# A two-layer gated cross-attention kernel: spectral products and idle matmuls moved, a weight load issued ahead of a bias load, half of an exponential split by head

## The chip, the cores and the metric

The kernel runs on one core of one Trainium2 chip. Every time is in microseconds of device time of one execution (us), unless a row says ns. A core has five engines that run their own instruction queues side by side and meet only at semaphores: TensorE (PE in the rows; PEld is its weight load), VectorE (DVE), ScalarE (ACT), GpSimd (POOL) and SyncE (SP, which here only issues transfers). One `nc.tensor.matmul` on 32-bit floats stands in the trace as two MATMUL instructions.

## The reference, cut to what matters

```python
# x: 2 x 1024 tokens of 256; ctx: 2 x 77 keys; 16 heads of 16; 8 experts, hidden size 1024
x = x + tanh(g_xattn[0]) * attention_0(layernorm(x), ctx, ctx, bias[2,16,1024,77], causal)
x = x + tanh(g_ffn[0])   * experts(layernorm(x))      # argmax gate, relu(x w1[e] + b1[e]) w2[e] + b2[e]
x = x + tanh(g_xattn[1]) * attention_1(layernorm(x), ctx, ctx)
x = x + tanh(g_ffn[1])   * spectral(layernorm(x))     # real(ifft(fft(x) @ (w_real + i w_imag))) + bias
```

The last step is linear in x, so the kernel builds one 256x256 matrix for it (`m_sb`): two pairs of products of the sparse spectral weights with cosine and sine matrices (the real part `arT` and the imaginary part `aiT`), and then M from those two and again the cosine and sine matrices.

## The kernel before, in words

The 2048 tokens are 16 tiles of 128. The kernel has five stages, one after the other on TensorE; the other engines follow it through semaphores.

**Attention 0.** A tile is worked on in two units of 8 heads each, so there are 32 units. A unit is: scores (TensorE, L521), plus bias into `s_sb` (DVE, L1124), maximum over the keys of each head (DVE, L1132, semaphore `maxed`), the maximum subtracted (POOL, L915, semaphore `subbed`), exp of all 616 columns in one instruction (ACT, L759, `exp_done`), five transposes (TensorE, L545), their copy to `pt_sb` (ACT, L703, `pt_ev`), and the product with the values (TensorE, L577). `attend` writes these steps for each engine with lags, `step(j, k)` being one unit's place. Each tile then has its division, output projection (L534, L563), residual, second layer norm (DVE, POOL) and gate logits (L589, L555, and DVE L1084 in `leave`). Four calls of `spectral` (L459) stand in the last steps of TensorE's `attend(0)`, from step UNITS + 3 on; they fill the two banks of `score_ps`, and ACT copies these to `arT` and `aiT`, which use the buffers `xn_sb` and `qT_sb`.

**Routing.** DVE turns the logits into expert numbers, slots and row lists, with three pieces of TensorE work in between: counts (L616, L617) and row lists (L633, which wait for DVE's `hots_made`). TensorE's queue has M (L625, `m_done`) between them, then `prepare(1)`: the context transposed (L422), copied by ACT, and the keys of layer 1 (L433). After the row lists come the values of layer 1 (L447) and 24 products with the identity that nobody reads (`keep_warm(24)`, L645). POOL gathers tokens by row list into `xn_sb` (L850) and waits for `m_done` before its first gather, because `arT` lies there.

**Experts.** 23 tiles, `expert_turns`. In turn t, TensorE does `hidden(t + 1)` (L667), transposes the tokens of tile t + 2 (L653) and does `outputs(t)` (L678). `w1_sb` has two buffers for the 1 MB weights w1 of a tile's expert. SP's queue is one order written by hand: in turn t the w1 of tile t + 2, which waits until `hidden(t)` has freed the buffer (`h_done`), then the row b2 of tile t + 2, which waits for `y_ev`, DVE's addition (L1311) behind `outputs(t)`:

```python
def load_w1_tile(t, parity):
    wait(sp, h_done, 2 * (t - 1))
def load_b2(t, parity):
    wait(sp, y_ev, t - 1)
```

SP runs in order: the w1 of tile t + 3 is issued behind the b2 of tile t + 2, and so behind `outputs(t)` and its addition, though `hidden(t + 1)`, which frees its buffer, stands ahead of `outputs(t)` on TensorE.

**Before attention 1.** A second `keep_warm(24)`. The experts' results go to DRAM (POOL, L856), come back to `y_all` (SP, L398), are added to x, and the first tiles are normed (DVE, L1007) before TensorE's first transposes (L471).

**Attention 1** has the same steps; its maximum is subtracted by DVE, and M is used in L555.

Of the kernel before, what the change touches and what calls it, by code (L numbers as in the profile page):

```python
# [5 lines left out]
ALU = mybir.AluOpType  # L6
# [54 lines left out]
def flamingo_kernel(nc, a, out):  # L61

    with ExitStack() as ctx:
# [79 lines left out]
        Y0 = NJ // 2 * PAIR - NT * D  # L143
        y_all = wide[:, Y0:Y0 + NT * D].rearrange("p (b j d) -> p b j d", b=B, d=D)
# [20 lines left out]
        arT = xn_sb[:, :, :]  # L165
        aiT = qT_sb[:, :, :, :].rearrange("p b c n -> p b (c n)")
# [121 lines left out]
        def _(sp):  # L288
# [87 lines left out]

            def turn(t, parity):
                load_w1_tile(t + 2, parity)
                load_b2(t + 2, parity)
# [31 lines left out]
        def _(pe):  # L411
            def prepare(l):

                s = L[l]
                wk = wkT if l == 0 else wk1
                pe.wait_ge(ctx_in if l == 0 else ctx1_in, 16)
                if l == 1:
                    pe.wait_ge(ar_ev, 2)
# [5 lines left out]
                t.then_inc(s["ctx_T"], 1)  # L424
                pe.wait_ge(s["ctx_ev"], 1)
                if l == 0:
                    pe.wait_ge(wT_ev, 1)
                else:
                    pe.wait_ge(l1w_in, 16 * 2)
                    pe.wait_ge(m_done, 1)  # L430
# [21 lines left out]
            def spectral(part, oc):  # L452
# [4 lines left out]
                for w, f in (one, two):  # L457
                    for ic in range(DC):
                        i = nc.tensor.matmul(score_ps[:, part, oc * D:(oc + 1) * D], w[:, ic, oc * P:(oc + 1) * P],  # L459
# [4 lines left out]
            def attend(l):  # L464
# [37 lines left out]
                def step(j, k):  # L502
                    if l == 0 and isinstance(j, int) and 0 <= 4 * j + k - UNITS - 3 < 2 * DC:
                        spectral((4 * j + k - UNITS - 3) // DC, (4 * j + k - UNITS - 3) % DC)
# [35 lines left out]
                    if unit_on(j, k, LAG_T):  # L540
                        k2 = (k - LAG_T) % 4
                        pe.wait_ge(s["exp_done"], 4 * j + k - LAG_T + 1)
                        wait(pe, s["pt_ev"], 4 * j + k - LAG_T)
                        for w in range(NW):
# [66 lines left out]
            prepare(0)  # L611
# [6 lines left out]
                             start=True, stop=True).then_inc(route_done, 1)  # L618
            pe.wait_ge(L[0]["pt_ev"], UNITS)
            pe.wait_ge(ar_ev, 2)  # L620
            for oc in range(DC):
                n = 0
                for w, f in ((arT, dft[0]), (aiT, dft[2])):
                    for ic in range(DC):
                        i = nc.tensor.matmul(pt_ps[:, 0, oc * D:(oc + 1) * D], w[:, ic, oc * P:(oc + 1) * P],  # L625
                                             f[:, ic, :], start=(n == 0), stop=(n == 2 * DC - 1))
                        n += 1
            i.then_inc(m_done, 1)
            prepare(1)
# [766 lines left out]
```

## Time and profile before

| | before |
|---|---|
| median of 3 runs | 560.76 us (560.62 to 561.93) |
| the profiled execution | 557.4 us |
| its span (first to last instruction) | 555.6 us |
| busy: PE, PEld | 495.3 us (89%), 437.7 us (79%) |
| busy: DVE, POOL, ACT | 296.1 us (53%), 219.7 us (40%), 202.2 us (36%) |
| chain that ended last: PE, DMA, DVE | 63%, 12%, 9% |
| of that chain, waits for w1 (`w_sb` in the rows) | 9% |

Busy shares are over the whole span, which has stages with different limits, so what a change in one stage is worth has to be read in that stage. The chain is followed back from the last instruction to what released it, step by step. A matmul's end is modelled, so a busy PE is not PE at its peak. `w_sb` in the rows is the memory of `w1_sb`.

### The profile page before, as it was taken

Reading aid. Unit: us, or ns where it says so; the run is one execution under the profiler, and the core shown is the slowest. Engines: PE = TensorE matmul, PEld = TensorE weight load, DVE = VectorE, ACT = ScalarE, POOL = GpSimd, SP = SyncE. Lnnn points to the kernel's source line nnn. Section 1 sums busy time; section 2 is a strip of 40 time slices with the busy share of each in tenths; the row PEclk is TensorE's granted clock in tenths of the full one; section 3 lists DMA queues with packets and bytes.
Section 4 is the critical chain, followed back from the end, with each engine's and each line's share of the span. In section 5 each row is a group of like instructions: output and inputs, shape, how many; then the busy total and the mean of one; then the engine's idle time right before and its main releaser. Section 6 shows DMA issues by size and latency. Waiting matters only on the chain.

```text
span 555.6 us, 10857 instructions
## 1 busy us (share of the span) xinstructions
PE 495.3 (89%) x3357; PEld 437.7 (79%) x3358; DVE 296.1 (53%) x687; ACT 202.2 (36%) x485; POOL 219.7 (40%) x302
## 2 busy tenths in 40 slices
PE   1879999999997999988988999998879999999984
PEld 1757888888776889987888988897769888889873
DVE  0567998898633804411212111211378988898744
ACT  2125556556421112211211221120147756656631
POOL 4399989989510102322222222211321433333222
PEclk9999999999978899999999999999959999999999
DMA  7999505044151235546545545650400000000001
GB/s 196 275 320 298 163 21 171 9 128 137 52 165 62 76 124 181 172 164 203 189 153 178 203 151 176 196 185 34 160 1 0 2 21 16 13 19 20 10 21 38
DMA packets 50809, 65.34 MB, mean 118 GB/s; under 512 B 4926, under 2 KB 42298, under 8 KB 50778
## 3 DMA queue, kind: packets, MB, share of 16 engines
q1 hardware_dynamic: 44954, 56.09, 32.0%
q0 software_dynamic: 2416, 6.43, 3.6%
q10 hardware_dynamic: 3408, 2.44, 1.4%
q8 instruction: 17, 0.28, 0.2%
q14 instruction: 14, 0.11, 0.1%
HBM read 57.73 MB, written 7.21 MB: 117 GB/s over the span
## 4 chain that ended last, share of the span: by engine, by line
PE 63%; DMA 12%; DVE 9%; issue 5%; SPq 3%; POOL 3%; ACT 3%; DVEq 1%; ACTq 0%; POOLq 0%
PE o_ps L678 9%; DMA w_sb<-in_L_ffn_w_dram 9%; PE o_ps L577 9%; PE pt_ps L667 8%; PE in_ps L478 5%; PE pt_ps L545 5%; PE out_ps L563 5%; PE out_ps L645 4%; PE out_ps L555 3%; PE score_ps L667 3%; PE score_ps L521 3%; DMA wide<-in_fside_Bx16xSxS_dram 2%; PE score_ps L517 2%; PE out_ps L534 2%; PE score_ps L459 2%
## 5 line engine op out<-in xcount | busy, mean ns | idle before, releaser
L678 PE MATMUL o_ps<-wide,hT 128*128 x368 | 83.3, 379 | 0.8 <-DVE ys_sb L1311 0.8
L577 PEld LDWEIGHTS o_ps<-vblk,pt_sb 124*128 124x128 f32 x640 | 79.5, 193 | 1.5
L577 PE MATMUL o_ps<-vblk,pt_sb 124*128 124x51 f32 x640 | 78.4, 270 | 0.0
L678 PEld LDWEIGHTS o_ps<-wide,hT 128*128 128x128 f32 x368 | 68.1, 190 | 9.5 <-issue 1.2
L759 ACT ACTIVATE s_sb<-s_sb 128x616 f32<-128x616 f32 x64 | 45.9, 717 | 42.4 <-POOL s_sb L915 40.3
L850 POOL DMA_INDIRECT xn_sb<-normed_x,row_u x23 | 22.4, 974 | 87.2 <-PE in_ps L653 69.3
L856 POOL DMA_INDIRECT expert_y<-ys_sb,row_u x23 | 23.3, 1011 | 84.9 <-DVE ys_sb L1311 84.9
L703 ACT ACTIVATE pt_sb<-pt_ps 124x640 f32<-124x640 f32 x64 | 44.6, 697 | 23.2 <-PE pt_ps L545 22.9
L667 PEld LDWEIGHTS pt_ps<-xnT_sb,w_sb 128*128 128x128 f32 x352 | 40.1, 192 | 14.7 <-DMA w_sb<-in_L_ffn_w_dram 13.4
L667 PE MATMUL pt_ps<-xnT_sb,w_sb 128*128 128x128 f32 x352 | 42.2, 278 | 10.5 <-DMA w_sb<-in_L_ffn_w_dram 9.9
L545 PE MATMUL pt_ps<-cst,s_sb 128*124 128x128 f32 x320 | 46.8, 278 | 1.8 <-ACT pt_sb L703 1.8
L667 PEld LDWEIGHTS score_ps<-xnT_sb,w_sb 128*128 128x128 f32 x384 | 44.2, 192 | 5.1 <-issue 4.1
L667 PE MATMUL score_ps<-xnT_sb,w_sb 128*128 128x128 f32 x384 | 45.3, 276 | 2.8 <-issue 2.2
L896 POOL TENSOR_TENSOR wide<-wide,rt_sb 128x616 f32<-128x616 f32 (+1 forms) x32 | 45.1, 1414 | 6.7 <-DMA wide<-in_fside_Bx16xSxS_dram 6.7
L864 POOL TENSOR_TENSOR po_ve<-po_mv,power 128x1 f32<-128x1 f32 x32 | 7.1, 221 | 98.0 <-DVE po_mv L1195 97.9
L703 ACT ACTIVATE xnT_sb<-in_ps 128x256 f32<-128x256 f32 x55 | 21.0, 383 | 62.8 <-PE in_ps L653 35.2
L545 PEld LDWEIGHTS pt_ps<-cst,s_sb 128*124 128x124 f32 x320 | 37.0, 141 | 8.7 <-issue 6.9
L1303 DVE TENSOR_SCALAR hT<-score_ps,b1T 128x128 f32<-128x128 f32 x48 | 13.5, 344 | 50.9 <-PE score_ps L667 50.9
L478 PE MATMUL in_ps<-xnT_sb,wq_sb 128*128 128x128 f32 x256 | 37.7, 294 | 2.5 <-ACT xnT_sb L703 2.2
L915 POOL TENSOR_TENSOR s_sb<-s_sb,mx_sb 128x616 f32<-128x616 f32 x32 | 39.6, 1237 | 1.0 <-DVE mx_sb L1132 1.0
L478 PEld LDWEIGHTS in_ps<-xnT_sb,wq_sb 128*128 128x128 f32 x256 | 33.7, 205 | 6.0 <-ACT xnT_sb L703 5.8
L828 ACT ACTIVATE hT<-pt_ps,b1T 128x128 f32<-128x128 f32 x44 | 12.6, 368 | 63.6 <-PE pt_ps L667 63.6
(168 smaller groups left out, 855.1 us busy)
## 6 DMA issues: line engine op xcount, KB each, us to landing
w_sb<-in_L_ffn_w_dram SPq DMA_DIRECT2D x23, 1024.0 KB, 6.2
wide<-in_fside_Bx16xSxS_dram SPq DMA_DIRECT2D x8, 1232.0 KB, 12.1
wide<-in_L_ffn_w_dram SPq DMA_DIRECT2D x8, 1024.0 KB, 7.0
wide<-expert_y SPq DMA_DIRECT2D x8, 256.0 KB, 3.9
out_dram<-x_sb SPq DMA_DIRECT2D x16, 128.0 KB, 1.9
b2t_sb<-in_L_ffn_b_dram SPq DMA_DIRECT2D x12, 128.0 KB, 2.9
b2s_sb<-in_L_ffn_b_dram SPq DMA_DIRECT2D x11, 128.0 KB, 2.9
x_sb<-in_x_dram SPq DMA_DIRECT2D x4, 256.0 KB, 8.9
```

The lines of the kernel that those rows point to most:

```text
L478: t = nc.tensor.matmul(in_ps[:, oc * P:(oc + 1) * P], wq_sb[:, ic, oc * P:(oc + 1) * P], xnT_sb[:, ic, :], start=(ic == 0), stop=(ic == DC ...
L545: t = nc.tensor.transpose(ptT(w), s_sb[:, k2, w * TW:(w + 1) * TW], ident)
L563: t = nc.tensor.matmul(out_ps[:, 0:D], oT_sb[:, b, ic, :], wo_sb[:, ic, :], start=(ic == 0), stop=(ic == DC - 1))
L577: t = nc.tensor.matmul(o_ps[:, b, at:at + WH * HV], pt_sb[0:TW, kv % 2, w * P:(w + 1) * P], vblk[0:TW, b, w, c, :, :].rearrange("p h e -> ...
L667: i = nc.tensor.matmul(h_ps[parity][:, f // 4, f % 4 * P:(f % 4 + 1) * P], w1_tile[parity][:, c, f * P:(f + 1) * P], xsT_sb[:, c, :], star ...
L678: i = nc.tensor.matmul(o_ps[:, 0, 0:D], hT_sb[parity][:, f, :], w2_sb[:, bass.ds(e * (FC * D) + f * D, D)], start=(f == 0), stop=(f == FC ...
L703: nc.scalar.activation(out_, in_, ACT.Copy).then_inc(s, 1)
L759: nc.scalar.activation(s_sb[:, kk, 0:UK], s_sb[:, kk, 0:UK], ACT.Exp).then_inc(s["exp_done"], 1)
L850: nc.gpsimd.indirect_dma_start(out=xs_sb[t % 2], out_offset=None, in_=xn_dram, in_offset=bass.IndirectOffsetOnAxis(row_u[:, 0, t:t + 1], 0 ...
L856: nc.gpsimd.indirect_dma_start(out=y_dram, out_offset=bass.IndirectOffsetOnAxis(row_u[:, 1, t:t + 1], 0), in_=y_sb[t % 2], in_offset=None) ...
L896: nc.gpsimd.tensor_tensor(v, v, pen[:, b, bass.ds(j, 1), :].to_broadcast([P, UH, KEYS]), ALU.add).then_inc(pen_done, 1)
L915: nc.gpsimd.tensor_tensor(v, v, mx_sb[:, k, :].unsqueeze(2).to_broadcast([P, UH, KEYS]), ALU.subtract).then_inc(subbed, 1)
```

## The change

- The four `spectral` calls leave the end of attention 0. They stand, all together and into `pt_ps`, between the transposes of the context and the keys in routing. `prepare(l)` is split in two for that (`turn_context`, `project_keys`). `arT` and `aiT` take the place of the spectral weights in `wide`.
- M leaves routing and stands behind the last expert tile. `y_all` moves to `w1_sb`, since its old place now holds M's inputs. POOL's gathers no longer wait for `m_done`.
- The first `keep_warm(24)` is dropped, the second becomes `keep_warm(10)`.
- SP loads w1 of tile 2 before turn 0, and in turn t w1 of tile t + 3 ahead of b2 of tile t + 2.
- In attention 0, DVE makes the negated maximum. ACT takes exp of heads 4 to 7 one by one, with that as bias, as soon as `maxed` allows; POOL adds it to heads 0 to 3 alone; ACT takes exp of these 308 columns after `subbed`.

```diff
-        y_all = wide[:, Y0:Y0 + NT * D].rearrange("p (b j d) -> p b j d", b=B, d=D)
+        y_all = w1_sb[:, 0:NT * D].rearrange("p (b j d) -> p b j d", b=B, d=D)
-        arT = xn_sb[:, :, :]
-        aiT = qT_sb[:, :, :, :].rearrange("p b c n -> p b (c n)")
+        arT, aiT = wfr, wfi
...
             load_b2(0, 0)
             load_b2(1, 1)
 
+            load_w1_tile(2, 0)
+
             def turn(t, parity):
-                load_w1_tile(t + 2, parity)
+                if not isinstance(t, int) or t + 3 < MT:
+                    load_w1_tile(t + 3, 1 - parity)
                 load_b2(t + 2, parity)
...
                 def step(j, k):
-                    if l == 0 and isinstance(j, int) and 0 <= 4 * j + k - UNITS - 3 < 2 * DC:
-                        spectral((4 * j + k - UNITS - 3) // DC, (4 * j + k - UNITS - 3) % DC)
...
+            turn_context(1)
             pe.wait_ge(L[0]["pt_ev"], UNITS)
-            pe.wait_ge(ar_ev, 2)
-            for oc in range(DC):
...
-            i.then_inc(m_done, 1)
-            prepare(1)
+            for part in range(2):
+                for oc in range(DC):
+                    spectral(part, oc)
+            project_keys(1)
             for t in range(NT):
...
             i.then_inc(route_done, 1)
+            pe.wait_ge(ar_ev, 2)
             prepare_values(1, 1)
-            pe.wait_ge(m_ready, 1)
             prepare_values(1, 0)
...
-            keep_warm(24)
...
             outputs(MT - 1, (MT - 1) % 2, expert(MT - 1))
-            keep_warm(24)
+            for oc in range(DC):
...
+            i.then_inc(m_done, 1)
+            keep_warm(10)
             attend(1)
...
-                        act.wait_ge(subbed if l == 0 else s["s_taken"], 4 * j + k)
-                        nc.scalar.activation(s_sb[:, kk, 0:UK], s_sb[:, kk, 0:UK], ACT.Exp).then_inc(s["exp_done"], 1)
+                        act.wait_ge(s["maxed"] if l == 0 else s["s_taken"], 4 * j + k)
+                        for h in range(QH if l == 0 else UH, UH):
+                            v = s_sb[:, kk, h * KEYS:(h + 1) * KEYS]
+                            nc.scalar.activation(v, v, ACT.Exp, bias=mx_sb[:, kk, h:h + 1])
+                        if l == 0:
+                            act.wait_ge(subbed, 4 * j + k)
+                        n = QK if l == 0 else UK
+                        nc.scalar.activation(s_sb[:, kk, 0:n], s_sb[:, kk, 0:n], ACT.Exp).then_inc(s["exp_done"], 1)
...
-                        v = s_sb[:, k, 0:UK].rearrange("p (h k) -> p h k", h=UH)
-                        nc.gpsimd.tensor_tensor(v, v, mx_sb[:, k, :].unsqueeze(2).to_broadcast([P, UH, KEYS]),
-                                                ALU.subtract).then_inc(subbed, 1)
+                        v = s_sb[:, k, 0:QK].rearrange("p (h k) -> p h k", h=QH)
+                        nc.gpsimd.tensor_tensor(v, v, mx_sb[:, k, 0:QH].unsqueeze(2).to_broadcast([P, QH, KEYS]),
+                                                ALU.add).then_inc(subbed, 1)
...
-            pool.wait_ge(m_done, 1)
...
-                                                AX_X, ALU.max).then_inc(s["maxed"], 1)
+                                                AX_X, ALU.max, negate=True).then_inc(s["maxed"], 1)
```

How the instructions stand on the engines, at three places. On TensorE, the end of attention 0 before, behind the last product with the values (x4 counts `nc.tensor.matmul` calls):

```order
L459 MATMUL score_ps<-wide 128x256 x4
L589 MATMUL out_ps<-cst,b2s_sb 128x128 x2
L459 MATMUL score_ps<-wide 128x256 x4
L534 MATMUL out_ps<-cst,on_sb 128x128 x2
L555 MATMUL out_ps<-gwT,rows 128x8 x2
L563 MATMUL out_ps<-wo_sb,oT_sb 128x256 x2
```

The same place on TensorE after the change, where lines 591, 534, 557 and 565 are what 589, 534, 555 and 563 were:

```order
L591 MATMUL out_ps<-cst,b2s_sb 128x128 x2
L534 MATMUL out_ps<-cst,on_sb 128x128 x2
L557 MATMUL out_ps<-gwT,rows 128x8 x2
L565 MATMUL out_ps<-wo_sb,oT_sb 128x256 x2
L591 MATMUL out_ps<-cst,b2t_sb 128x128 x2
```

The products with `wide` are gone from between the steps of the last tiles. On TensorE in routing before, from the second half of M to the first expert tile:

```order
L625 MATMUL pt_ps<-wide,xn_sb 128x256 x2
L625 MATMUL pt_ps<-wide,qT_sb 128x256 x2
L422 MATMUL score_ps<-cst,s_sb 128x77 x4
L433 MATMUL score_ps<-pt_sb,kv_sb 128x154 x4
L633 MATMUL o_ps<-hi_hot,lo_hot 128x46 x16
L447 MATMUL pt_ps<-kv_sb,pt_sb 124x96 x20
L645 MATMUL out_ps<-cst 128x256 x24
L653 MATMUL in_ps<-cst,xn_sb 128x128 x2
L667 MATMUL score_ps<-xnT_sb,w_sb 128x128 x16
```

The same stretch of TensorE's queue after the change, from the counts on:

```order
L619 MATMUL o_ps<-rt_sb,cst 128x128
L620 MATMUL o_ps<-rt_sb,cst 128x128
L420 MATMUL score_ps<-cst,s_sb 128x77 x4
L461 MATMUL pt_ps<-wide 128x256 x16
L435 MATMUL score_ps<-pt_sb,kv_sb 128x154 x4
L631 MATMUL o_ps<-hi_hot,lo_hot 128x46 x16
L449 MATMUL pt_ps<-kv_sb,pt_sb 124x96 x20
L649 MATMUL in_ps<-cst,xn_sb 128x128 x2
L663 MATMUL score_ps<-xnT_sb,w_sb 128x128 x16
```

M (8 calls) has gone from ahead of the row lists and the 16 spectral calls stand there in its place; nothing stands between the values and the first expert tile any more. On ACT, one unit of attention 0 before:

```order
L716 ACTIVATE qT_sb<-in_ps,cols 128x128 [waits scored_0,q_done_0]
L717 ACTIVATE qT_sb<-in_ps,cols 128x128
L759 ACTIVATE s_sb<-s_sb 128x616 [waits subbed]
L703 ACTIVATE pt_sb<-pt_ps 124x640 [waits pt_done_0]
L703 ACTIVATE xnT_sb<-in_ps 128x256 [waits q_done_0,xnT_done_0]
```

And the same unit on ACT after the change:

```order
L720 ACTIVATE qT_sb<-in_ps,cols 128x128 [waits scored_0,q_done_0]
L721 ACTIVATE qT_sb<-in_ps,cols 128x128
L761 ACTIVATE s_sb<-s_sb,mx_sb 128x77 [waits maxed_0]
L761 ACTIVATE s_sb<-s_sb,mx_sb 128x77 x3
L765 ACTIVATE s_sb<-s_sb 128x308 [waits subbed]
L707 ACTIVATE pt_sb<-pt_ps 124x640 [waits pt_done_0]
L707 ACTIVATE xnT_sb<-in_ps 128x256 [waits q_done_0,xnT_done_0]
```

Five instructions take the place of one, four of them behind `maxed` alone.

## Rows read from the trace of the kernel before

**Rows 1.** Attention 0: start:end, us, busy PE PEld DVE ACT POOL, clock, DMA, GB/s.

```profile
88.00:150.00 62.00, 61.53 (x465) 51.64 (x464) 51.94 (x103) 35.27 (x76) 51.91 (x63) 1.00 0.31 100
```

**Rows 2.** Chain that ended last (start us, us, what), one tile of attention 0.

```profile
107.78 1.05 PE o_ps L577 x10
...
115.77 1.05 PE o_ps L577 x10
```

**Rows 3.** Groups by form: busy us, mean ns of one | idle before it, released by.

```profile
L759 ACT ACTIVATE s_sb<-s_sb 128x616 f32<-128x616 f32 x64 | 45.9, 717 | 42.4 <-POOL s_sb L915 40.3 <-DVE s_sb L1137 1.6
...
L915 POOL TENSOR_TENSOR s_sb<-s_sb,mx_sb 128x616 f32<-128x616 f32 x32 | 39.6, 1237 | 1.0 <-DVE mx_sb L1132 1.0
...
L905 POOL TENSOR_TENSOR x_sb<-x_sb,rows 128x256 f32<-128x256 f32 x20 | 14.8, 744 | 0.0
...
L716 ACT ACTIVATE qT_sb<-in_ps,cols 128x128 f32<-128x128 f32 x32 | 11.6, 364 | 11.6 <-PE in_ps L478 11.6
```

**Rows 4.** The chain at the start of attention 0.

```profile
40.44 1.19 POOL s_sb L915
```

**Rows 5.** Timeline (start us, us, engine, line, what) of the end of attention 0.

```profile
159.72 1.86 PE L577 MATMUL o_ps<-vblk,pt_sb 124*128 124x51 f32 x10
...
161.37 3.74 PE L459 MATMUL score_ps<-wide 128*128 128x256 f32 x8
...
172.38 1.89 PE L459 MATMUL score_ps<-wide 128*128 128x256 f32 x8
...
176.46 0.17 DVE L1084 TENSOR_TENSOR logit<-out_ps,gb 128x8 f32<-128x8 f32 x1 [1.64 <-PE out_ps L555]
```

**Rows 6.** Timeline of the end of attention 1.

```profile
541.34 1.22 PE L577 MATMUL o_ps<-vblk,pt_sb 124*128 124x51 f32 x10
...
552.57 0.48 DVE L1089 SCALAR_TENSOR_TENSOR x_sb<-out_ps,tg,x_sb 128x256 f32<-128x256 f32 x1 [2.15 <-PE out_ps L555]
```

**Rows 7.** The chain through routing to the first expert tile.

```profile
179.84 5.59 PE pt_ps L625 x16
...
187.06 1.32 PE score_ps L433 x8
188.78 4.39 PE pt_ps L447 x40
193.17 10.39 PE out_ps L645 x48
204.34 3.84 PE score_ps L667 x32
```

**Rows 8.** A stretch of routing, columns as in rows 1.

```profile
178.60:184.00 5.40, 5.38 (x15) 4.48 (x16) 3.68 (x14) 0.00 (x0) 0.00 (x0) 0.50 0.00 0
```

**Rows 9.** Transfers issued from 190.0 to 190.7: count, KB, us from issue to landing.

```profile
w_sb<-in_L_ffn_w_dram SPq DMA_DIRECT2D x1, 1024.0 KB, 4.8
xn_sb<-normed_x,row_u POOLq DMA_INDIRECT x1, 5.0
```

**Rows 10.** Groups by form of `hidden`, even tiles and odd tiles.

```profile
L667 PE MATMUL score_ps<-xnT_sb,w_sb 128*128 128x128 f32 x384 | 45.3, 276 | 2.8 <-issue 2.2 <-ACT xnT_sb L703 0.6
...
L667 PE MATMUL pt_ps<-xnT_sb,w_sb 128*128 128x128 f32 x352 | 42.2, 278 | 10.5 <-DMA w_sb<-in_L_ffn_w_dram 9.9 <-ACT xnT_sb L703 0.5 <-issue 0.2
```

**Rows 11.** The chain through two expert tiles (SPq is SP's queue).

```profile
239.88 3.84 PE pt_ps L667 x32
...
248.29 0.34 SPq L362
...
249.54 7.04 DMA w_sb<-in_L_ffn_w_dram
...
256.62 3.84 PE pt_ps L667 x32
```

**Rows 12.** Timeline between the experts and attention 1.

```profile
397.00 0.41 DVE L1007 TENSOR_SCALAR xn_sb<-x_sb,in_mv,in_rs 128x256 f32<-128x256 f32 x1
...
398.92 0.38 PE L471 MATMUL in_ps<-cst,xn_sb 128*128 128x128 f32 x2
```

More of the change, by code:

```diff
@@ L424, in prepare, with project_keys @@
                 t.then_inc(s["ctx_T"], 1)
+            def project_keys(l):
+                s = L[l]
+                wk = wkT if l == 0 else wk1
                 pe.wait_ge(s["ctx_ev"], 1)
@@ L458, in spectral @@
                     for ic in range(DC):
-                        i = nc.tensor.matmul(score_ps[:, part, oc * D:(oc + 1) * D], w[:, ic, oc * P:(oc + 1) * P],
+                        i = nc.tensor.matmul(pt_ps[:, part, oc * D:(oc + 1) * D], w[:, ic, oc * P:(oc + 1) * P],
                                              f[:, ic, :], start=(n == 0), stop=(n == 2 * DC - 1))
@@ L543, in step @@
                         wait(pe, s["pt_ev"], 4 * j + k - LAG_T)
+                        if l == 1 and isinstance(j, int) and 4 * j + k == LAG_T:
+                            pe.wait_ge(m_ready, 1)
                         for w in range(NW):
@@ L610, in _ @@
             turn_weights(0, 2)
-            prepare(0)
+            turn_context(0)
+            project_keys(0)
             attend(0)
@@ L618, in _ @@
                              start=True, stop=True).then_inc(route_done, 1)
+            turn_context(1)
             pe.wait_ge(L[0]["pt_ev"], UNITS)
-            pe.wait_ge(ar_ev, 2)
-            for oc in range(DC):
[L622 to L627, printed above, removed]
-            i.then_inc(m_done, 1)
-            prepare(1)
+            for part in range(2):
+                for oc in range(DC):
+                    spectral(part, oc)
+            project_keys(1)
             for t in range(NT):
@@ L696, in _ @@
             outputs(MT - 1, (MT - 1) % 2, expert(MT - 1))
-            keep_warm(24)
+            for oc in range(DC):
+                n = 0
+                for w, f in ((arT, dft[0]), (aiT, dft[2])):
+                    for ic in range(DC):
+                        i = nc.tensor.matmul(pt_ps[:, 0, oc * D:(oc + 1) * D], w[:, ic, oc * P:(oc + 1) * P],
+                                             f[:, ic, :], start=(n == 0), stop=(n == 2 * DC - 1))
+                        n += 1
+            i.then_inc(m_done, 1)
+            keep_warm(10)
             attend(1)
@@ L736, in step @@
                 def step(j, k):
-                    if l == 0 and isinstance(j, int) and 4 * j + k == UNITS + 8:
-                        act.wait_ge(ar_done, 2 * DC)
-                        copy(arT.rearrange("p b n -> p (b n)"), score_ps[:, 0, :], ar_ev)
-                        copy(aiT.rearrange("p b n -> p (b n)"), score_ps[:, 1, :], ar_ev)
                     if k % 2 == 0:
@@ L810, in _ @@
             attend(0)
-            act.wait_ge(m_done, 1)
-            nc.scalar.activation(m_sb[:, :, :].rearrange("p c n -> p (c n)"), pt_ps[:, 0, :], ACT.Copy,
-                                 scale=1.0 / D).then_inc(m_ready, 1)
             keep_context(1)
+            act.wait_ge(ar_done, 2 * DC)
+            copy(arT.rearrange("p b n -> p (b n)"), pt_ps[:, 0, :], ar_ev)
+            copy(aiT.rearrange("p b n -> p (b n)"), pt_ps[:, 1, :], ar_ev)
             def keep_xs(t):
@@ L843, in _ @@
             expert_turns(act, turn)
+            act.wait_ge(m_done, 1)
+            nc.scalar.activation(m_sb[:, :, :].rearrange("p c n -> p (c n)"), pt_ps[:, 0, :], ACT.Copy,
+                                 scale=1.0 / D).then_inc(m_ready, 1)
             attend(1)
```

6 lines of the change are left out of this document (1 added, 5 removed).

## The prediction, made before the changed kernel was run

> **What bounds the kernel now.** I read the page's busy shares and its chain first, then the chain stage by stage, then the timeline at the seams between stages. In attention 0 TensorE is busy 61.5 of 62.0 us, and no other engine passes 52 [rows 1]. The chain agrees: one tile, 107.78 to 115.77, is 7.99 us of TensorE alone [rows 2]. ACT idles 42.4 us ahead of its exps, 40.3 of that for POOL's subtraction [rows 3], but this softmax wait lies off the chain, except at the start, where the chain runs through POOL [rows 4]. At the seam to routing the products L459 stand inside the last tiles' steps: the last attention product ends at 161.58, the last logit only at 176.63, 15.0 us later [rows 5]. Attention 1 walks the same steps without such products: 542.56 to 553.05, 10.5 us [rows 6]. In routing the chain goes through M (5.59), the keys (1.32), the values (4.39) and then 10.39 us of products that nobody reads [rows 7]. In the expert stage TensorE waits in front of `hidden`, on every other tile for w1: 9.9 us named so, and 2.2 put down to "issue" [rows 10]. That "issue" I read as the same wait, since the waits fall at the ends of loads. Why w1 is late stands in the chain: the first product of a tile ends at 243.72, but SP issues b2 at 248.29 and w1 only at 249.54, 7.04 us before TensorE can go on at 256.62 [rows 11].
>
> **The change, part by part.** Everything is counted against the profiled execution, 557.4 us.
>
> *Exp in attention 0.* POOL handles 308 instead of 616 columns: between half of 1237 ns and all of it; by the 744 ns of a 256-column operation I take 0.82 us, 0.42 less [rows 3]. ACT had one exp of 717 ns. Now it has one over half the columns (0.36 to 0.72; I take 0.45), and four of 77 columns. If cost went by length alone those four would be 0.36 us; at the 364 ns of a 128-column activation each they would be 1.46 [rows 3]; as neighbours overlap a little I take 1.0. So ACT has 0.7 us more a unit, 22 us in all. What covers it is the wait for POOL, 40.3 us over 32 units, 1.26 each: the four need only `maxed`, which is there before POOL starts. If that cover went, up to 22 us could reach the chain. `maxed` always precedes `subbed`, so nothing queued on ACT behind the new wait (the copy to `pt_sb`, for which TensorE waits) waits longer than before. Gain: TensorE is full in the steady part, so nothing there but crumbs (0.3). At the start the chain passes POOL's subtraction three times ([rows 4] is the last of them), 3 x 0.42, and the shorter second exp saves 0.27: 1.8 us. Ends: 4 gained, 3 lost.
>
> *Spectral products out of the tail.* Their group of 8 takes 3.74 us at first and 1.89 at last [rows 5], so each is 0.47 at a low clock and 0.24 at a high one. Without them the tail should take attention 1's 10.5 us [rows 6], less about 1 because the gate logits are 8 columns wide and not 256, more by about 1 because TensorE, with less to do, should stay at the low level: 10.3, against 15.0. Gain 4.7. Ends: 3 if ACT and DVE set more of it, 6 if the clock stays up.
>
> *Routing, from the last logit (176.63) to the first expert tile (204.34): 27.7 us now* [rows 5, 7]. M started 3.2 us behind the last logit [rows 7]. Now the four context transposes stand there (0.5), and then all 32 spectral products, twice what M had. TensorE was granted 0.50, that is 1.2 GHz, for 5.4 us from the counts on although busy for all of it [rows 8]; the counts begin at 2.0, so the low level should last to about 7.4 or a little more. That makes some 9 products at 0.47 and 23 at 0.24: 9.7, since the moment of the rise is open I take 10.1. They end at 13.8, keys at 15.1, row lists (0.6) at 15.7, values (4.39) at 20.1. The row lists are then 3.5 us later than they are now (12.1), so this move costs something. DVE makes the gather list from them: the gather was issued some 1.5 us behind the row lists, and took 5.0 to land [rows 7, 9]. So tokens land at 22.2, and w1, whose list does not need the row lists, is there earlier (4.8, [rows 9]). Transposes and copy add 0.7: first expert tile at 22.7 instead of 27.7. Gain 5.0: the dropped 10.39 us, less what the spectral products and the gather, which is late next, take back. Ends: 1 and 8. POOL's dropped wait for `m_done` is worth nothing: the row lists come later than it did.
>
> *w1 ahead of b2.* In turn t, w1 of tile t + 3 can go when `hidden(t + 1)` ends. In the pair shown that is 243.72 + 0.2 instead of 249.54, 5.6 us sooner [rows 11]. A load of 7.04 then lands at 251, and TensorE would ask for it at about 254.6, a turn without waits being 7.35 (3.84 of `hidden`, the rest transposes and outputs). Both SP waits come in the order of TensorE's events, so SP does not block on b2 in front of w1. b2 itself goes a load later but has two turns. So the waits for w1 go: 9.9 + 2.2 [rows 10] and what lies between, 13 us. Ends: 9 if loads still touch the limit now and then, 14.
>
> *Before attention 1.* M (16 products at 0.24, 3.8 us) and 20 idle instructions (10.39 / 48 x 20 = 4.3) end 8.1 us after the experts, 24 calls took 10.4. TensorE was late here: the normed tile was ready at 397.41, the transposes started at 398.92 [rows 12], with their weights a little before. Gain 1.2; what is late next is DVE's norm. ACT copies M in a wait. Ends: 0 and 1.5. `y_all` in `w1_sb` adds no wait, as its loads already waited for the last tile.
>
> Sum: 1.8 + 4.7 + 5.0 + 13 + 1.2 = 25.7; 557.4 - 25.7 = 531.7. The median of the three runs, 560.76, stands 3.4 above the profiled execution, and I carry that over: **535 us**.
>
> **Rivals.**
>
> *The clock stays low.* With `keep_warm` gone and a thinner tail, TensorE could be held at 1.2 GHz through routing. Then 32 products take 15.0 instead of 10.1, keys and values up to twice as long (5.7 more): 10.6 more, 546 us. For it: in routing TensorE sat at 0.50 for 5.4 us while busy [rows 8]. Against it: the work is one unbroken run now, and M was at the high level before it ended. The Trainium skill, page "TensorE: Matmul & The Clock Gate", section "Why this matters for your kernels", says to leave TensorE no idle gaps between bursts, or it falls back to the lower clock; by it, dropping filler is dangerous, and the time would be these 546. The trace agrees with the rule where TensorE is idle ahead of routing, yet here real products take the filler's place.
>
> *The tail does not shrink,* because ACT's copies, DVE's additions and POOL's statistics set it and the spectral products filled holes. Against it: 10.5 in attention 1 [rows 6]. It gives 535 + 4.5 = 539.5.
>
> *w1 is still late on every other tile,* because at 7.35 us a turn its transfer shares the DMA engines with gathers and scatters and lengthens beyond the 10.7 us that it now has. For half of the 13: 541. Against it: loads took 4.8 and 7.04 in the rows [rows 9, 11].
>
> *The shorter softmax helps everywhere:* TensorE's ends are modelled and "full" may hide waits. Then some 5 us more: 530.
>
> *Slower: ACT becomes the bound of attention 0.* It is busy 35.3 of 62.0 us, 2.3 of a unit's 4.0 [rows 1, 2]. My 0.7 makes that 3.0. It decides from 4.0 on, and to eat all 25.7 us it would have to reach 4.8: 2.5 added, each small exp some 0.7 us. The nearest row, 128 columns with a bias, is 364 ns [rows 3]. Time then 561 or more. The Trainium skill, page "ScalarE: Activation LUTs", section "What ACT_TABLE_LOAD costs", gives an activation with a pointer as bias about 280 ns and 0.83 ns a column, which warns against cutting one exp into five; an estimate from it is 0.34 us each, and no bound.
>
> **How the numbers follow.** Forecast 0.56, clock stays low 0.14, tail unchanged 0.10, softmax helps more 0.12, w1 still late 0.04, ACT the bound 0.04. The forecast's own ends give 529 to 541. The range must leave out no more than 0.2: 526 takes in the softmax rival with a good tail, and 546 reaches the middle of the clock rival, which leaves out half of that, ACT, and the far end of the good cases. A measurement of this kernel can tell about 0.3% from no change. All cases but the last are faster by more than that: 0.95; of ACT's 0.04 I give one quarter to no change, and 0.01 to the two losses meeting: same 0.02, slower 0.03.
>
> **What the changed profile would show.** Right: no wait for w1 ahead of `hidden` from the third tile on, turns of 7.35; the last logit some 10 us after the last attention product; the first expert tile some 23 us after the last logit, with the gather, not TensorE, as the last to arrive; ACT about 22 us busier and POOL about 13 less; attention 0's tiles still near 8.0. Wrong: exps of heads above 0.5 us each, tiles of attention 0 longer than 8.2, a clock of 0.50 still there when the first expert tile starts, loads of w1 above 10 us.

## The result, and the profile after

The changed kernel takes **535.47 us** (median of 4 runs, 532.52 to 537.13), the kernel before 560.69 beside it (554.85 to 561.93): a ratio of 0.9564, interval 0.9485 to 0.9643. Every ratio here is formed from the runs of the faster of two states alone, and need not be the quotient of the two medians beside it. The profiled execution took 537.13 us (span 535.3). It lies 1.7 us above its median, that of before 3.3 below, so the two traces differ by 20.3 us where the medians differ by 25.2. What follows divides the 20.3.

Busy time on the page after:

```profile
PE 482.4 (90%) x3281; PEld 429.6 (80%) x3282; DVE 295.9 (55%) x687; ACT 224.4 (42%) x613; POOL 202.8 (38%) x302
```

ACT has 22.2 us more, POOL 16.9 less. The groups by form that answer to [rows 3] and [rows 10] (busy us, mean ns of one | idle before it, released by):

```profile
L663 PE MATMUL score_ps<-xnT_sb,w_sb 128*128 128x128 f32 x384 | 46.9, 283 | 0.6 <-ACT xnT_sb L707 0.6
L663 PE MATMUL pt_ps<-xnT_sb,w_sb 128*128 128x128 f32 x352 | 41.2, 275 | 0.5 <-ACT xnT_sb L707 0.5
...
L761 ACT ACTIVATE s_sb<-s_sb,mx_sb 128x77 f32<-128x77 f32 x128 | 35.4, 358 | 2.1 <-DVE mx_sb L1140 2.1
L924 POOL TENSOR_TENSOR s_sb<-s_sb,mx_sb 128x308 f32<-128x308 f32 x32 | 23.4, 731 | 1.5 <-DVE mx_sb L1140 1.5
...
L765 ACT ACTIVATE s_sb<-s_sb 128x308 f32<-128x308 f32 x32 | 14.6, 456 | 0.9 <-POOL s_sb L924 0.9
```

The reader is to see two things. Of the waits ahead of `hidden`, 2.8 + 10.5 us before [rows 10], 1.1 are left, none for w1. ACT's wait for POOL, 40.3 us before [rows 3], is 0.9: it is filled with the small exps.

One tile of attention 0 in the chain, to be held against [rows 2]:

```profile
106.36 1.05 PE o_ps L579 x10
...
114.34 1.05 PE o_ps L579 x10
```

It still takes 7.98 us, all of it TensorE's; the whole stage is only shifted, by 1.42 us here. The chain through routing, which answers to [rows 7]:

```profile
176.50 9.08 PE pt_ps L461 x32
185.58 1.05 PE score_ps L435 x8
186.63 0.41 PE o_ps L631 x16
...
188.26 7.32 DMA xn_sb<-normed_x,row_u
...
195.72 0.67 PE in_ps L649 x2
```

The gather now decides, and took 7.32 us, not the 5.0 of [rows 9]. TensorE's timeline behind it, and TensorE's clock there (windows: start:end, us, busy PE PEld DVE ACT POOL, clock, DMA share, GB/s):

```profile
195.72 0.66 PE L649 MATMUL in_ps<-cst,xn_sb 128*128 128x128 f32 x2 [4.29 <-DMA xn_sb<-normed_x,row_u]
196.93 5.84 PE L663 MATMUL score_ps<-xnT_sb,w_sb 128*128 128x128 f32 x32 [0.55 <-ACT xnT_sb L707]
```

```profile
188.00:191.00 3.00, 3.00 (x30) 3.00 (x30) 2.75 (x8) 0.00 (x0) 2.07 (x2) 1.00 0.93 366
191.00:194.00 3.00, 0.43 (x4) 0.26 (x3) 0.72 (x2) 0.00 (x0) 0.00 (x0) 1.00 0.97 357
194.00:197.00 3.00, 0.73 (x3) 0.35 (x3) 0.00 (x0) 0.38 (x1) 0.35 (x1) 0.56 0.35 127
197.00:200.00 3.00, 3.00 (x14) 3.00 (x15) 0.00 (x0) 0.00 (x0) 0.59 (x1) 0.50 0.16 44
200.00:203.00 3.00, 2.99 (x22) 2.75 (x20) 0.04 (x1) 1.14 (x4) 0.00 (x0) 0.81 0.00 0
```

TensorE waited 4.29 us, the granted clock fell to 0.50 (1.2 GHz) during the wait, and the first expert tile took 5.84 us, most of them at that level (the clock rises again in the last row); before, it took 3.84 [rows 7].

The end of attention 0 and the place between the experts and attention 1, answering to [rows 5] and [rows 12], in DVE's timeline and in that of all engines:

```profile
172.60 0.17 DVE L1092 TENSOR_TENSOR logit<-out_ps,gb 128x8 f32<-128x8 f32 x1 [2.29 <-PE out_ps L557]
```

```profile
375.44 0.41 DVE L1015 TENSOR_SCALAR xn_sb<-x_sb,in_mv,in_rs 128x256 f32<-128x256 f32 x1
...
376.00 0.41 PE L473 MATMUL in_ps<-cst,xn_sb 128*128 128x128 f32 x2 [0.91 <-DVE xn_sb L1015]
```

In the second place TensorE now waits 0.91 us for the normed tile. Stage by stage the 20.3 us are: up to the last logit 3.9 (176.66 to 172.80, where routing's first operation starts; 1.4 of it at the start of attention 0, 2.5 at its end); routing 3.5 (27.7 to 24.1); first expert tile to last outputs 14.0 (184.4 to 170.4); before attention 1 1.5 (10.2 to 8.7); and attention 1 gave 2.6 back (156.6 to 159.3). That last part is a low clock at its very end, where before's profiled execution stayed at 1.00 (TensorE's timeline; these two groups took 1.10 and 1.13 before):

```profile
521.77 1.81 PE L557 MATMUL out_ps<-m_sb,rows 128*128 128x256 f32 x4 [0.81 <-ACT oT_sb L749]
...
530.16 2.07 PE L557 MATMUL out_ps<-m_sb,rows 128*128 128x256 f32 x4 [0.47 <-ACT rows L707]
```

### The profile page after: what moved, and what is told of

The parts are those of the page before. It is cut to its first block, busy times and chain, and to the rows that moved or that the text cites. A ratio compares the mean times of both kernels' runs of the same rounds, so it can differ in the third digit from the quotient of the medians.

```text
span 535.3 us, 10847 instructions
## 1 busy us (share of the span) xinstructions
PE 482.4 (90%) x3281; PEld 429.6 (80%) x3282; DVE 295.9 (55%) x687; ACT 224.4 (42%) x613; POOL 202.8 (38%) x302
## 3 DMA queue, kind: packets, MB, share of 16 engines
q0 software_dynamic: 2416, 6.43, 3.4%
## 4 chain that ended last, share of the span: by engine, by line
PE 73%; DVE 11%; DMA 5%; issue 4%; ACT 3%; SPq 2%; POOL 1%; DVEq 0%; ACTq 0%; POOLq 0%
PE o_ps L674 15%; PE o_ps L579 10%; PE score_ps L663 8%; PE pt_ps L663 7%; PE out_ps L565 5%; PE pt_ps L547 5%; PE in_ps L480 5%; PE out_ps L557 4%; PE score_ps L521 4%; DMA wide<-in_fside_Bx16xSxS_dram 2%; PE out_ps L534 2%; PE score_ps L517 2%; PE pt_ps L461 2%; DVE mx_sb L1136 2%; DMA xn_sb<-normed_x,row_u 1%
## 5 line engine op out<-in xcount | busy, mean ns | idle before, releaser
L663 PEld LDWEIGHTS score_ps<-xnT_sb,w_sb 128*128 128x128 f32 x384 | 46.7, 199 | 1.5 <-ACT xnT_sb L707 1.0
L663 PE MATMUL score_ps<-xnT_sb,w_sb 128*128 128x128 f32 x384 | 46.9, 283 | 0.6 <-ACT xnT_sb L707 0.6
L765 ACT ACTIVATE s_sb<-s_sb 128x308 f32<-128x308 f32 (+1 forms) x64 | 37.5, 586 | 3.0 <-DVE s_sb L1145 1.8
L834 ACT ACTIVATE hT<-score_ps,b1T 128x128 f32<-128x128 f32 x48 | 13.7, 368 | 57.7 <-PE score_ps L663 57.7
L565 PE MATMUL out_ps<-wo_sb,oT_sb 128*128 128x256 f32 x128 | 36.8, 413 | 0.0
```

Of the source, the lines that this page charges most:

```text
L565: t = nc.tensor.matmul(out_ps[:, 0:D], oT_sb[:, b, ic, :], wo_sb[:, ic, :], start=(ic == 0), stop=(ic == DC - 1))
L663: i = nc.tensor.matmul(h_ps[parity][:, f // 4, f % 4 * P:(f % 4 + 1) * P], w1_tile[parity][:, c, f * P:(f + 1) * P], xsT_sb[:, c, :], star ...
L765: nc.scalar.activation(s_sb[:, kk, 0:n], s_sb[:, kk, 0:n], ACT.Exp).then_inc(s["exp_done"], 1)
```

## The experiments

Twelve kernels ran, in three sets of four (the first two on one chip, the third on another), each set beside runs of the kernel before. The intervals are some 0.8% wide to either side, so the stages are read from the traces. "Gate" is L555 of before, a product that each of the 16 tiles of attention 0 has once; "logit" is the start of routing's first operation; "lag" is how long the first gather was issued behind the first w1 load, and its landing is known where the chain runs through it; times in us:

| profiled execution | first gate at | 13th gate to logit | logit to first expert tile | lag, issue to landing | first expert tile | it to last outputs | last outputs to end |
|---|---|---|---|---|---|---|---|
| before | 65.9 | 18.3 | 27.7 | 0.1, 5.0 | 3.84 | 184.4 | 166.8 |
| changed | 64.5 | 15.8 | 24.1 | 1.9, 7.3 | 5.84 | 170.4 | 168.0 |
| e1 w1 alone | 66.4 | 18.3 | 27.0 | 0.1, not on the chain | 3.84 | 168.4 | 169.4 |
| e2 exp alone | 63.7 | 15.0 | 28.0 | 0.1, not on the chain | 3.84 | 185.3 | 170.2 |
| e5 moves alone | 65.9 | 12.3 | 22.1 | 1.5, 5.7 | 6.43 | 185.7 | 165.7 |
| e3 idle in wait | 64.7 | 11.9 | 23.9 | 2.0, not on the chain | 3.84 | 168.4 | 170.9 |
| e4 gather first | 63.8 | 14.4 | 19.8 | 1.8, 3.3 | 3.84 | 168.6 | 168.8 |
| e6 spectral back | 64.5 | 18.3 | 19.4 | 0.1, 5.2 | 3.84 | 168.4 | 165.9 |
| e7 tail filled 1 | 63.6 | 11.1 | 19.9 | 2.1, 3.2 | 3.84 | 170.2 | 165.8 |
| e8 tail filled 2 | 63.7 | 16.6 | 19.4 | 0.1, 5.2 | 3.84 | 170.1 | 168.8 |
| e9 changed again | 64.0 | 11.9 | 24.2 | 2.0, 7.3 | 5.88 | 170.4 | 168.3 |
| e10 gather sent | 63.8 | 11.1 | 19.6 | 0.1, 5.1 | 6.44 | 171.0 | 167.9 |
| e11 and filled | 64.8 | 16.0 | 19.6 | 0.1, 5.1 | 6.33 | 170.9 | 164.9 |
| e12 spectral half | 64.4 | 14.1 | 19.9 | 0.1, 5.3 | 3.84 | 168.4 | 168.8 |

### The parts alone: e1, e2, e5

**e1, w1 alone:** the kernel before with SP's new order.

```diff
+            load_w1_tile(2, 0)
             def turn(t, parity):
-                load_w1_tile(t + 2, parity)
+                if not isinstance(t, int) or t + 3 < MT:
+                    load_w1_tile(t + 3, 1 - parity)
                 load_b2(t + 2, parity)
```

> The kernel before with one part of the change alone: each w1 load is issued one turn earlier and ahead of the b2 load. Theory: this is the largest term. PE's wait for w1 ahead of every other hidden tile goes, turns become about 7.25 us on average, the time from first expert tile to last outputs falls from 184.4 to about 168.4 us, so some 16 us less on a warm first tile: 545 us. Rival (the changed order works only together with the moved spectral products and idle matmuls): under 5 us gained, 556 us or more.

Measured: 543.55 us beside 555.80, ratio 0.9706 (0.9629 to 0.9783). The groups of `hidden` by form:

```profile
L670 PE MATMUL score_ps<-xnT_sb,w_sb 128*128 128x128 f32 x384 | 44.9, 275 | 0.6 <-ACT xnT_sb L706 0.6
L670 PE MATMUL pt_ps<-xnT_sb,w_sb 128*128 128x128 f32 x352 | 41.2, 275 | 0.5 <-ACT xnT_sb L706 0.5
```

The waits are gone without the rest of the change, and the stage is 16.0 us shorter. The rival falls.

**e2, exp alone:** the kernel before with the split softmax.

```diff
+                        for h in range(QH if l == 0 else UH, UH):
+                            v = s_sb[:, kk, h * KEYS:(h + 1) * KEYS]
+                            nc.scalar.activation(v, v, ACT.Exp, bias=mx_sb[:, kk, h:h + 1])
...
-                        v = s_sb[:, k, 0:UK].rearrange("p (h k) -> p h k", h=UH)
+                        v = s_sb[:, k, 0:QK].rearrange("p (h k) -> p h k", h=QH)
```

> The kernel before with the split exp alone. Theory: only the start of attention 0 gains, 1.4 us by the first steady tile, and the steady tiles stay at 8.0 us because PE sets them: about 559.3 us, within the scatter of runs; ScalarE's busy time rises by 22 us and GpSimd's falls by 13 to 17. Rival one: ScalarE becomes the bound of attention 0, tiles over 8.2 us, 563 us or more. Rival two: the softmax helps in every tile, tiles 7.8 us, 557 us or less.

Measured: 554.90 us beside 555.80, ratio 0.9994 (0.9946 to 1.0042): no change that the times can tell. The trace puts the first gate 2.2 us earlier and leaves the tiles at 8.0. Over all fourteen traces the first gate stands at 66.1 on average in the three without the split and at 64.1 in the eleven with it: 2.0 us. Both rivals fall.

**e5, moves alone:** the changed kernel with the diffs of e1 and e2 undone.

> The changed kernel with the w1 order and the exp put back as they were before, so that the moved spectral products and the dropped idle matmuls are all that is left of the change. Theory (the parts add up): the end of attention 0 gains about 3 us, the routing 3.5 us, the stretch before attention 1 about 1.5 us; the experts keep their wait for w1 ahead of every other hidden tile; about 8 us less than the kernel before. Rival one: the moves only carry the work to another place on PE's path, under 3 us less. Rival two: the parts overlap, 12 us or more less here.

Measured: 552.33 us beside 558.83, ratio 0.9899 (0.9808 to 0.9990). The four runs spread from 545.83 to 556.43 us, so the interval leaves 0.1 to 1.9%: rival two is out, and rival one, under 3 us, is not excluded by the times. The profiled execution is the fastest of the four; in it 6.1 us are gained up to the last logit and 5.6 in routing, and 1.3 lost in the experts. The three ratios fall 2.9, 0.1 and 1.0% below 1, 4.0 together (the quotients of the medians give 3.5). The whole change gave 4.4 (3.6 to 5.2) at first and 3.5 (2.9 to 4.2) in e9: within these intervals the parts add up, and w1 is most of it.

### Why the first expert tile is cold: e3

Ten idle matmuls are put where TensorE waits for the gather.

```diff
+            keep_warm(10)
+
             def turn_xs(t, parity):
```

> The changed kernel with ten idle matmuls (4.3 us at full clock) put between the values and the first turn of rows, where PE now waits 4.3 us for the gather. Theory: that wait lets the clock fall, and the fall costs the first hidden tile 2.0 us (5.84 instead of 3.84); with the idle matmuls the tile takes about 3.8 us at 1.00 and the time falls by 2.0 us to 533.5. Rival: the wait isn't what lowers the clock (it would fall then whatever PE does, or rise again in time by itself): no change, 535.5, the first tile still over 5 us.

Measured: 533.64 us, ratio 0.9553 (0.9491 to 0.9615). By the times it can't be told from the change; the place itself, in TensorE's timeline:

```profile
187.59 4.51 PE L643 MATMUL out_ps<-cst 128*128 128x256 f32 x20
191.94 0.38 PE L651 MATMUL in_ps<-cst,xn_sb 128*128 128x128 f32 x2
192.88 3.84 PE L665 MATMUL score_ps<-xnT_sb,w_sb 128*128 128x128 f32 x32 [0.56 <-ACT xnT_sb L709]
```

The tile takes 3.84 us again and the expert stage 168.4 instead of 170.4. The dropped idle matmuls were not idle to the clock: the change took 24 of them out and paid 2.0 us for the wait that took their place.

### Why the gather is late: e4, e6, e12

**e4, gather first:** SP holds the second w1 load, and the b2 loads behind it, until the gather has landed.

```diff
+            sp.wait_ge(xs_in[0], 16)
             load_w1_tile(1, 1)
```

> The changed kernel with the second w1 load and the first two b2 loads held back until the first gather has landed. Theory: the first gather takes 7.3 us because 2 MB of w1 were issued ahead of it; with 1 MB it lands in 5.0 us or less, PE's wait falls from 4.3 to 2 us or less, the clock stays at 1.00 and the first hidden tile takes 3.8 us: 4 to 6 us less, 530 us; the second w1 load, issued near 192, lands in about 5 us, about when the second tile wants it. Rival one: the gather's 7.3 us are its own (descriptors, GpSimd), not the loads': it lands 7 us after its issue, no gain, 535.5 or up to 3 us more where the second w1 load comes late.

Measured: 529.55 us, ratio 0.9469 (0.9407 to 0.9531). The chain:

```profile
186.02 3.32 DMA xn_sb<-normed_x,row_u
...
190.14 4.88 DMA w_sb<-in_L_ffn_w_dram
...
195.16 1.91 PE pt_ps L664 x15
```

The gather lands 3.32 us after its issue, routing takes 19.8 us and the first tile is warm. The rival falls. The price is small: the held load ends the wait ahead of the second tile, 0.67 us.

**e6, spectral back:** the spectral products and their copies stand in the end of attention 0 again; the idle matmuls stay dropped, M stays behind the experts.

```diff
+                    if l == 0 and isinstance(j, int) and 0 <= 4 * j + k - UNITS - 3 < 2 * DC:
+                        spectral((4 * j + k - UNITS - 3) // DC, (4 * j + k - UNITS - 3) % DC)
...
+            pe.wait_ge(ar_ev, 2)
             turn_context(1)
-            for part in range(2):
-                for oc in range(DC):
-                    spectral(part, oc)
             project_keys(1)
```

> The changed kernel with the spectral products (and the copies of their results) back in the end of attention 0 and the context turned behind them; the idle matmuls stay dropped, M stays behind the experts. Theory: from the last steady tile (its gate product) to the last logit 15 to 18 us instead of 12 to 16, so 3 us more; in the routing nothing stands between counts and keys, the row lists start when VectorE has the last one-hot, 12 us after the last logit instead of 13.7, and the first expert tile starts 22 to 23 us after it instead of 24; PE waits longer and the tile is cold: in all 1 to 3 us slower than the changed kernel, 537 to 538. Rival one: the products cost the routing all of their 9 us; without them the first expert tile starts 15 to 17 us after the last logit and the kernel is 4 us or more faster than the changed one. Rival two: in the end of attention 0 they are free (PE waits there anyway): 2 us faster.

Measured: 530.83 us beside 558.83, ratio 0.9511 (0.9433 to 0.9589). I had expected it to be slower than the change; if anything it is faster. TensorE's timeline:

```profile
161.25 3.43 PE L461 MATMUL score_ps<-wide 128*128 128x256 f32 x8
...
164.73 1.89 PE L461 MATMUL score_ps<-wide 128*128 128x256 f32 x8
...
193.69 0.41 PE L648 MATMUL in_ps<-cst,xn_sb 128*128 128x128 f32 x2 [0.19 <-DMA xn_sb<-normed_x,row_u]
194.66 3.84 PE L662 MATMUL score_ps<-xnT_sb,w_sb 128*128 128x128 f32 x32 [0.56 <-ACT xnT_sb L706]
```

The end of attention 0 is 18.3 us again, but routing takes 19.4 instead of 24.1, 3 us less than I had worked out. My theory went by the row lists alone. What it left out is the gather: here the row lists start 9.4 us after the last logit instead of 13.7, DVE ends the tile list and the row list at about the same time, the gather is issued 0.1 us behind the first w1 load and ahead of the second, and lands 5.2 later.

**e12, spectral half:** the real part in the end of attention 0, the imaginary part behind the counts.

```diff
+                    if l == 0 and isinstance(j, int) and 0 <= 4 * j + k - UNITS - 5 < DC:
+                        pe.wait_ge(s["pt_ev"], UNITS)
+                        spectral(0, 4 * j + k - UNITS - 5)
...
-            for part in range(2):
-                for oc in range(DC):
-                    spectral(part, oc)
+            for oc in range(DC):
+                spectral(1, oc)
```

> The changed kernel with half of the spectral products (those of the real part) in the end of attention 0, half behind the counts. Theory: behind the counts PE has 8 us while VectorE makes the one-hots; half the products and the keys fit into it, so the row lists start when VectorE is done, the gather is issued beside the first w1 load, ahead of the second, and lands 5.2 us after it; the first expert tile starts 19.5 us after the last logit and warm. The end of attention 0 grows by 1 to 2 us against the changed kernel. Net 3 us less than the changed kernel beside it. Rival: half the products cost the end of attention 0 as much as they save in the routing: no change.

Measured: 530.40 us beside 533.41 of the change on the same chip, ratios to before 0.9526 (0.9425 to 0.9627) and 0.9646 (0.9578 to 0.9713): the 3 us that were expected, though the intervals still touch. The chain now runs through DVE's one-hots to the gather, past TensorE:

```profile
180.07 2.41 DVE lo_hot L1282 x4
...
184.45 5.34 DMA xn_sb<-normed_x,row_u
...
190.89 3.84 PE score_ps L665 x32
```

**e9, changed again:** the changed kernel, unaltered, beside e10 to e12.

> The changed kernel once more, unaltered, beside the three that follow. Theory: the stages read alike as in its first trace (first expert tile 24 us after the last logit, the gather 7.2 us or more after its issue because two w1 loads are issued ahead of it); what differs between executions is where the clock is low, at the end of attention 0 and at both ends of attention 1. Rival: the gather's landing scatters by itself, 5 us this time.

Measured: 533.41 us beside 555.49. Routing again takes 24.2 us, the gather 7.31, the first tile 5.88: the landing does not scatter by itself. What scatters is the end of attention 0 (11.9 here, 15.8 in the first trace).

### The clock at the ends: e7, e8, e10, e11

**e7 and e8:** e4 with one, or two, idle matmuls at the head of each of the last seven steps of attention 0.

```diff
+                    if l == 0 and isinstance(j, int) and 4 * j + k > UNITS + 2:
+                        for _ in range(1):
+                            nc.tensor.matmul(score_ps[:, 0, 0:D], ident, cst[:, C_ID:C_ID + D], start=True, stop=True)
```

> The changed kernel with the second w1 load behind the first gather (as in the run before, 529.55 us), and one idle matmul at the head of each of the seven last steps of attention 0 on PE, 0.43 us each at full clock. Theory: PE's waits at the end of attention 0 let the clock fall, and the fall doubles products on the path; with the waits part filled it stays at 1.00 longer, and from the last steady tile's gate product to the last logit it is 11 to 12 us instead of 14.4: 2 to 3 us less. Rival: the idle matmuls are themselves on the path (3.0 us at full clock, 6 at half) and the clock falls in spite of them: up to 3 us more.

> As the run before, with two idle matmuls at each of these steps (14 of them, 6.0 us at full clock). Theory: the clock stays at 1.00 through the end of attention 0, and what is filled beyond PE's waits (0.5 to 0.8 us each) lengthens it: from the last steady tile's gate product to the last logit 12 to 13 us, 1 to 2 us less than without. Rival: clock as without them, 14 to 18 us, slower by up to 4 us.

Measured: 528.05 us (ratio 0.9462, 0.9387 to 0.9538) and 532.33 (0.9524, 0.9431 to 0.9617) beside 558.83. With one, the clock was 1.00 to 167 and the end took 11.1 us; with two it fell between 155 and 157 all the same, and the end took 16.6. Inconclusive: e10 and e11 have the one idle matmul too, and took 11.1 and 16.0. In e7 and e8 the held w1 load took 6.4 us or more and the second expert tile waited for it, so the expert stage took 170.2 and 170.1 us with a warm first tile; that led to e10.

**e10, gather sent:** e7, with the second w1 load held only until the gather is issued. **e11** adds idle matmuls ahead of two waits at the start of attention 1.

```diff
                 gather(t)
+                if t == 0:
+                    pool.sem_inc(rows_asked, 1)
...
-            sp.wait_ge(xs_in[0], 16)
+            sp.wait_ge(rows_asked, 1)
             load_w1_tile(1, 1)
...
+                        if l == 1 and isinstance(j, int) and j == 0 and c == 0:
+                            for _ in range(3 + b):
+                                nc.tensor.matmul(out_ps[:, 0:D], ident, cst[:, C_ID:C_ID + D], start=True, stop=True)
```

The last three added lines are e11's.

> The changed kernel with the second w1 load held only until the first gather has been issued (not landed), and one idle matmul at the head of each of the last steps of attention 0. Theory: a transfer lands with the loads that were issued ahead of it, so the gather needs only to be issued ahead of the second w1 load: it lands about 5.2 us after the first w1 load's issue, first expert tile 19 to 20 us after the last logit, and the second w1 load is there when the second tile wants it, so that first expert tile to last outputs is 168.4 us and not 170.2: 1 to 2 us less than with the load held until the landing (528.05 us on another chip). Rival: the second load slows the gather however late it is issued: landing 6 us or more, no gain.

> As the run before, with three and four idle matmuls (1.3 and 1.7 us at full clock) ahead of the first two waits for q in attention 1, where PE now waits 1.5 to 2.4 us and the clock falls to 0.50 for some 10 us in every trace so far. Theory: with these waits filled the clock stays at 1.00 and the start of attention 1 takes 2 to 4 us less. Rival: DVE and ScalarE set the start, or the clock falls all the same: no change, up to 1.5 us more where the idle matmuls stand in the way.

Measured beside 555.49: e10 529.42 us (0.9586, 0.9498 to 0.9674), e11 530.61 (0.9596, 0.9523 to 0.9670). In e10 the gather lands 5.14 us after its issue, as expected, but the first tile is cold after all:

```profile
185.74 0.66 PE L654 MATMUL in_ps<-cst,xn_sb 128*128 128x128 f32 x2 [2.53 <-DMA xn_sb<-normed_x,row_u]
186.96 6.44 PE L668 MATMUL score_ps<-xnT_sb,w_sb 128*128 128x128 f32 x32 [0.55 <-ACT xnT_sb L712]
```

so the expert stage took 171.0 us, not 168.4. The early landing is not the work of the new semaphore: SP issued the second load 1.30 us after the first, and in the changed kernel, without it, 1.24. The gather went out 0.1 us behind the first load because TensorE's clock stood at 1.00 from 157 to 184, so that the spectral products in routing took 7.12 us (9.08 in the changed kernel's chain) and the row lists started 10.8 us after the last logit, not 13.7:

```profile
170.12 7.12 PE L463 MATMUL pt_ps<-wide 128*128 128x256 f32 x32
```

e8 and e11 read the same: products 7.12 us, row lists at 10.8, lag 0.1. In e7, with e10's TensorE queue but the clock at 0.50 from 170 to 173, the row lists started at 13.9 and the lag was 2.1. So in these traces whether the gather falls behind the second load hangs on the clock in routing, and what the hold until the issue is worth was not tested.

In e11 the start of attention 1 (first projection of q to first product with `wo_sb`) took 26.3 us, within the 25.8 to 27.3 of the other traces: filling these waits bought nothing.

The best version is e4 or e7. e4's interval, 0.9407 to 0.9531, lies below that of the change in e9 (0.9578 to 0.9713), and touches the first one (0.9485 to 0.9643).

## Why the prediction came out as it did

The forecast of 535 met 535.47 us, and that it met it so closely is luck. Trace against trace the sum said 25.7 us and 20.3 came: 1.4 for 1.8, 2.5 for 4.7, 3.5 for 5.0, 14.0 for 13, 1.5 for 1.2, and 2.6 lost in attention 1. The medians agree because the profiled execution of before lay 3.3 us below its median and that of the changed kernel 1.7 above. Two of the terms are wrong in opposite directions.

- *Exp, 1.8 us predicted:* 1.4 in the first pair of traces, 2.0 over all. Half exp 456 ns (0.45 taken), POOL 731 ns (0.82), four small exps 1.10 us (1.0), tiles 7.98. ACT's 22 us more stayed covered, which settles the slower rival: a small exp is 358 ns. An estimate from the Trainium skill, page "ScalarE: Activation LUTs", section "What ACT_TABLE_LOAD costs", was 0.34 us each; the trace agrees.
- *Spectral products out of the tail, 4.7 predicted:* without them 13.3 us from the 13th gate to the logit (five traces), with them 17.5 (four): 4.2, though single traces overlap (11.9 to 15.8, 15.0 to 18.3). By the step's own measure, last attention product to last logit, the tail is 10.9 us, predicted 10.3; the stage gained only 2.5 in the first pair, as the clock was at 0.50 from 157 on and in before only from 160. The place was right. But e6 shows that the move as a whole gave nothing: the same products cost routing 4.7 (24.1 against 19.4). They do so where the clock is low: with all of them in routing at 1.00, e8, e10 and e11 took 19.4 to 19.6 there. I had written that the move costs something there, from the row lists alone.
- *Routing, 5.0 predicted: this step failed.* It gave 3.5, less 2.0 for the cold first tile. TensorE's part was better than I had it: row lists 13.7 us after the last logit, not 15.1, because the spectral products took 9.1 us and not 10.1 and the keys 1.05 and not 1.32. Then the gather took 7.3 instead of the 5.0 of [rows 9], a row in which it was issued ahead of the second w1 load. I moved the row lists later than the w1 loads and kept the price of the old order. And I let the gather be the last to arrive without asking what TensorE's clock does in that wait, though I had named a clock of 0.50 at the first expert tile as a sign of being wrong: the clock rival had the right mechanism in another place.
- *w1 ahead of b2, 13 predicted: mis-sized.* 16.0 in e1, and in the change 14.0 with the cold tile in it. The waits named were 12.2 of this. The rest is that a wait costs more than its idle time. From one product behind a wait to the next, 239.88 to 256.62, is 16.74 us [rows 11], two turns without waits are 14.48 (the last two rows), a difference of 2.26 for a wait of 1.98 (TensorE's timeline of before, then of after):

```profile
256.62 3.84 PE L667 MATMUL pt_ps<-xnT_sb,w_sb 128*128 128x128 f32 x32 [1.98 <-DMA w_sb<-in_L_ffn_w_dram]
```

```profile
210.82 3.73 PE L663 MATMUL score_ps<-xnT_sb,w_sb 128*128 128x128 f32 x32
...
218.06 3.73 PE L663 MATMUL pt_ps<-xnT_sb,w_sb 128*128 128x128 f32 x32
```

  My turn "without waits", 7.35, was one that followed a wait; a turn is 7.24.
- *Before attention 1, 1.2 predicted:* 1.5, with DVE's norm next, as said.
- *The clock rival:* it stayed low to about 8 us after the last logit, near the 7.4 that I took, and was at 1.00 for the values, so the 546 did not come. Its small form did: the first expert tile took 5.84 us behind the wait and 3.84 with idle matmuls in it (e3). This bears out the rule of the Trainium skill, page "TensorE: Matmul & The Clock Gate", section "Why this matters for your kernels", to leave no idle gap between bursts.

The 2.6 us given back in attention 1 are not the change's: last outputs to end is 164.9 to 170.9 us over fourteen traces, with the change or without, and the clock is low in some of them at that stage's end.

## What to carry to other kernels

When a step moves, price its transfer by what will be issued ahead of it in the new order, not by the row of the old one. Before filler matmuls are dropped, look at what TensorE will wait for in their place and what the tile behind that wait costs at the low clock. A move of work out of one stage is worth nothing until the stage that takes it in has been counted to its end, its DMAs and its clock included.

## What was not expected of the hardware

- **A gather lands with the loads issued ahead of it.** With one w1 load of 1 MB ahead it landed 5.1 to 5.4 us after that load's issue, whether it was issued 0.1 us behind it (before, e6, e8, e10 to e12) or 1.8 to 2.1 (e4, e7); with two ahead, 9.2 to 9.3 after the first (changed kernel, e9); 1.5 behind the first, about when the second goes out, 7.2 (e5). It goes through another queue (q0 on the page) than SP's loads (q1). The changed kernel's DMA packets show that the data themselves are late, and not only the semaphore. Its gather was issued at 188.26 and needs at most 3.3 us of its own (e4, e7), but from 188.3 to 192.5 only SP's loads move (queue: packets, MB, share of 16 engines):

```profile
q1 hardware_dynamic: 403, 1.59, 94.4%
```

  From 192.5 to 194.7 it moves too, with the start of the second gather:

```profile
q1 hardware_dynamic: 267, 0.52, 69.4%
q0 software_dynamic: 68, 0.20, 25.1%
```

  In e10, with one load ahead, the whole gather (48 packets, 0.13 MB) moves from 184.5 to 185.3, as the first load ends. The Trainium skill, page "DMA: Bandwidth & Descriptors", section "Queues, rings and completion order", has a DMA engine take turns between queues, and has a transfer's semaphore wait for all earlier writes of its DMA engine. The second is not what made the gather late here; why its turn came so late no run tells.
- **The same kernel meets the clock differently each time.** The end of attention 0 in the changed kernel took 15.8 and 11.9 us, and a wait of 2.5 us ahead of the first expert tile left it cold in e10 and e11 (6.44, 6.33 us), as one of 2.64 did in e5 (6.43), and warm in e8 (3.84, wait 2.55). What decides that stays open; filling the waits did not make it steady (e7, e8, e10, e11).
